# One subtraction over all channel chunks instead of sixteen, in a LayerNorm on eight cores

**Profile.** How to read it: one execution, slowest core, us unless ns; L and a number is a source line. 1 busy time by engine, 2 the same in 40 slices (tenths; PEclk the granted TensorE clock), 3 DMA queues, 4 the chain that set the end, 5 groups by cost and what they waited for, 6 DMA issues and landing times.

```text
span 1595.5 us, 15234 instructions; the slowest of 8 cores (1588.4 to 1595.5 us)
## 1 busy us (share of the span) xinstructions
PE 1148.3 (72%) x5480; PEld 472.8 (30%) x5480; DVE 490.4 (31%) x666; ACT 430.3 (27%) x776; POOL 23.2 (1%) x47
## 2 busy tenths in 40 slices
PE   0348744999963999947763876379998289996675
PEld 0023211444420444312322322134443034432232
DVE  0162144112248023251125222421222821424311
ACT  0334531221120100115544543112212111011454
POOL 0000000000000000000000000000000000000000
PEclk9969986999985999979976988689999589998898
DMA  9700000324220244270110000023242013430011
GB/s 148 173 1 0 1 1 0 64 56 80 49 44 1 54 79 80 53 188 1 53 53 1 1 0 0 1 40 64 55 80 40 13 31 75 80 70 10 0 53 53
DMA packets 14297, 73.65 MB, mean 46 GB/s; under 512 B 2576, under 2 KB 2576, under 8 KB 8720
## 3 DMA queue, kind: packets, MB, share of 16 engines
q0 software_dynamic: 6208, 55.58, 19.4%
q1 hardware_dynamic: 8016, 17.10, 3.1%
HBM read 119.86 MB, written 8.39 MB: 80 GB/s over the span
## 4 chain that ended last, share of the span: by engine, by line
PE 63%; DVE 16%; ACT 9%; issue 5%; DMA 4%; another core or an unknown queue 1%; DVEq 0%; ACTq 0%; POOL 0%; SPq 0%; POOLq 0%
PE pb L516 8%; PE pb L779 8%; PE pb L1061 7%; PE pb L833 7%; PE pb L1014 7%; PE pb L810 7%; PE pb L984 7%; ACT h L507 6%; PE pb L498 5%; DVE varb L396 3%; DVE hn L945 3%; DMA wslot<-ip_blob 3%; DMA y<-outb 2%; PE pb L470 1%; DVE hn L936 1%
## 5 line engine op out<-in xcount | busy, mean ns | idle before, releaser
L507 ACT ACTIVATE h<-pb,consts_sb 128x512 bf16<-128x512 f32 (+1 forms) x320 | 165.5, 621 | 119.7 <-PE pb L498 119.5
L516 PE MATMUL pb<-h,ffn_sb 128*128 128x512 bf16 (+1 forms) x640 | 127.1, 353 | 58.7 <-ACT h L507 58.7
L984 PE MATMUL pb<-hn,wslot 128*128 128x512 bf16 x512 | 126.4, 399 | 56.9 <-DVE hn L945 55.1
L779 PE MATMUL pb<-xn,wslot 128*128 128x512 bf16 (+1 forms) x768 | 135.4, 324 | 34.7 <-DVE xn L749 34.7
L498 PE MATMUL pb<-h,ffn_sb 128*128 128x512 bf16 (+1 forms) x640 | 136.9, 347 | 18.6 <-ACT h L507 8.8
L850 DVE SCALAR_TENSOR_TENSOR h<-pb,consts_sb,gate 128x512 bf16<-128x512 f32 x64 | 48.1, 751 | 293.9 <-PE pb L833 293.9
L1061 PE MATMUL pb<-h,wslot 128*128 128x512 bf16 x512 | 115.7, 380 | 2.1 <-DVE h L1025 2.1
L833 PE MATMUL pb<-ph,wslot 128*128 128x512 bf16 x512 | 116.0, 379 | 0.0
L810 PE MATMUL pb<-xn,wslot 128*128 128x512 bf16 x512 | 115.7, 379 | 0.0
L791 ACT CAST ph<-pb 128x512 bf16<-128x512 f32 (+1 forms) x96 | 43.7, 455 | 262.7 <-PE pb L779 262.6
L1014 PE MATMUL pb<-m,wslot 128*128 128x512 bf16 x512 | 110.8, 379 | 1.9 <-ACT m L994 1.9
(11 more groups left out here) (89 smaller groups left out, 951.5 us busy)
## 6 DMA issues: line engine op xcount, KB each, us to landing
wslot<-ip_blob POOLq DMA_DIRECT2D x16, 1536.0 KB, 11.9
wslot<-fc_blob POOLq DMA_DIRECT2D x8, 1024.0 KB, 8.4
wslot<-cp_blob POOLq DMA_DIRECT2D x8, 1024.0 KB, 8.8
wslot<-ow_blob POOLq DMA_DIRECT2D x8, 1024.0 KB, 8.5
y<-outb SPq DMA_DIRECT2D x32, 256.0 KB, 2.1
ffn_sb<-ffn_blob POOLq DMA_DIRECT2D x1, 5120.0 KB, 35.5
xcur_sb<-x SPq DMA_DIRECT2D x1, 4224.0 KB, 21.9
xcur_sb<-x SPq DMA_DIRECT2D x2, 2048.0 KB, 63.2
```

What stands on the lines that cost most here:

```text
L507: c2 = E.inc("s", s.activation(Hqb[:, mq * 512:mq * 512 + w], pt[bi][:, :w], AF.Gelu_apprx_tanh, bias=ccol("b1", m), scale=1.0))
L516: ii = t.matmul(pt[u2[mu]][:, :w], fftile("U2", k, mu), Hqb[:, kq * 512:kq * 512 + w], start=(qq == 0 and kq == 0), stop=(qq == 3 and kq = ...
L779: ii = t.matmul(pt[bi][:, :w], ws_tile(ci, "ip", ("Wh", k, ml)), xn[:, k * TH + tcol:k * TH + tcol + w], start=(k == 0), stop=(k == 7))
L984: ii = t.matmul(pt[bi][:, :w], ws_tile(ci, "fc", ("fc", m % 2, k)), hn[:, k * HT + t0o:k * HT + t0o + w], start=(k == 0), stop=(k == 15))
```

**Starting point.**

| what | value |
|---|---|
| time, median of 2 runs | 1595.26 us (1595.18 to 1595.33) |
| the profiled execution's own time | 1596.54 us |
| its span on the slowest core | 1595.5 us |
| PE busy | 1148.3 us (72%), 5480 matmuls |
| DVE busy | 490.4 us (31%), 666 instructions |
| ACT busy | 430.3 us (27%) |
| subtraction L936 | 64 instructions, 26.8 us busy |
| multiplication L945 | 64 instructions, 48.1 us busy |
| `fc` matmuls L984 | 512, 126.4 us busy, idle before them 56.9 us, of it 55.1 us for L945 |
| chain that ended last | L945 3% and L936 1% of the span |

**Computes.**

```python
h = jnp.transpose(conv, (0, 2, 1)) * gate
residual = h
hn = _layernorm(h, ln_g, ln_b)        # (h - mean) * rsqrt(var + eps) * g + b
m = jax.nn.silu(hn @ fc_w.T + fc_b) @ cproj_w.T + cproj_b
h = m + residual
return h @ out_w.T
```

**Change tried.** The subtraction is taken out of the loop over chunks. Each tile now has one subtraction over all 16 chunks, by three-dimensional views of `h` and `hn` and the mean row repeated with stride zero; both stand ahead of the loop. The loop keeps the 32 multiplications, its `E.dep` and `hn_ready`.

```diff
+                    for si, (tcol, w) in enumerate(OWN_TILES):
+                        t0o = tcol - HALO
+                        msl = mS if si == 0 else mS2
+                        bmsl = B["mS"] if si == 0 else B_xb3[0]
+                        E.r_wait("v", bmsl)
+                        E.r_wait("v", B_h)
+                        E.w_wait("v", B_hn)
+                        c2 = E.inc("v", v.tensor_tensor(
+                            hn_v(t0o, w), h_v(t0o, w),
+                            bc_ap(msl[:, 0:w], IC, w), ALU.subtract))
+                        E.note_r("v", bmsl, c2)
+                        E.note_r("v", B_h, c2)
+                        E.note_w("v", B_hn, c2)
                     hn_ready = [0] * IC
                     for k in range(IC):
                         for si, (tcol, w) in enumerate(OWN_TILES):
...
-                            E.r_wait("v", bmsl)
-                            E.r_wait("v", B_h)
-                            E.w_wait("v", B_hn)
-                            c2 = E.inc("v", v.tensor_tensor(
-                                hn[:, base:base + w], h[:, base:base + w],
-                                msl[:, 0:w], ALU.subtract))
-                            E.note_r("v", bmsl, c2)
-                            E.note_r("v", B_h, c2)
-                            E.note_w("v", B_hn, c2)
                             E.r_wait("v", brsl)
                             E.r_wait("v", B["consts"])
                             E.dep("v", B_hn)
```

More of the change, by code:

```diff
@@ L928, in build_nc @@
                             base = k * HT + t0o
-                            msl = mS if si == 0 else mS2
                             rsl = rS if si == 0 else rS2
-                            bmsl = B["mS"] if si == 0 else B_xb3[0]
                             brsl = B["rS"] if si == 0 else B_xb3[1]
-                            E.r_wait("v", bmsl)
-                            E.r_wait("v", B_h)
-                            E.w_wait("v", B_hn)
-                            c2 = E.inc("v", v.tensor_tensor(
-                                hn[:, base:base + w], h[:, base:base + w],
-                                msl[:, 0:w], ALU.subtract))
-                            E.note_r("v", bmsl, c2)
-                            E.note_r("v", B_h, c2)
-                            E.note_w("v", B_hn, c2)
                             E.r_wait("v", brsl)
```

**Forecast.** VectorE was taken to set the pace: per half 8.9 us of subtractions plus 27.2 us of multiplications make 36.1 us against 38.9, saving 2.8 us, 5.6 in all from 1595.26 us; forecast 1589.7 us, range 1586.5 to 1594.5.

**Outcome.** The kernel now needs 0.5% less time.

The changed kernel takes 1589.44 us (median of 12 runs) where the kernel before took 1598.48 us (median of 11 runs, the 2 shown ahead among them). The ratio of the two is 0.995 with a 95% interval of 0.9938 to 0.9962: faster by 0.5%, well clear of noise and within 2%. On 1595.26 us the ratio makes 8.0 us (6.1 to 9.9), where 5.6 us were forecast. The median of 1589.44 us lies closer to the forecast 1589.7 us than the forecast deserves: the two executions that it started from (1595.26 us) are among the fastest of the kernel before, whose median is 3.2 us higher, and the measured gain is 8.0 us and not 5.6.

The account below looks back on a forecast made before the run.

Parts of the forecast that it names:

- one subtraction over 16 chunks at 4.43 us: VectorE ahead of the multiplication loop: each merged subtraction over 8,192 elements takes 4.43 us, 8.9 us for both per half.
- The lost overlap: VectorE's 32 multiplications: each waits for the one before, 0.75 + 0.10 us, so 32 x 0.85 = 27.2 us per half.
- TensorE loses nothing by starting later: TensorE's first `fc` matmul comes some 8 us later, but its first group ends with the last chunk as before.
- The climb afterwards should cost the same: TensorE after the wait for `hn`: its clock already stands at 0.50, and the climb afterwards costs the same as before.
- The strongest case against the gain: VectorE's strided 16-chunk subtraction takes 6.0 us instead of 4.43: stage 39.2 us, time 1596 us; no separate chance given.

**Why the prediction was right, and what it left out.**

The main cause of the measured gain is that the two normalisation stages became shorter on VectorE, whose last multiplication releases TensorE's dense matmuls: 36.14 us instead of 38.9 us each. Cut out of the trace core by core, from VectorE's reciprocal ahead of the changed place to the next one behind it, the two pieces of the span that hold it fell by 3.09 and 2.93 us, 6.0 of the 8.0 us (6.1 to 9.9) that the ratio of 0.995 makes. Three runs show that this place sets the time. With the multiplications freed from waiting for one another, the stage fell to 30.15 us and the kernel to 0.9888 of the time before. With the change in one half alone, only that half's piece fell, by 3.1 us. With the large subtractions split up again, the pieces went back to within 0.15 us of those before.

**The forecast took one subtraction over 16 chunks at 4.43 us: right.** It took 4,422 ns. The three sizes, 419 ns for 512 elements, 2,292 ns for 4,096 and 4,422 ns for 8,192, lie on one line: 0.52 ns per element and some 150 ns on top (419 - 512 x 0.523 = 151). The Trainium skill, in "VectorE: DVE Perf Modes", section "The TRN2 errata — SBUF-src ops pay a fixed extra latency per instruction", says that a large tile pays the fixed latency once and many small tiles pay it each time, and gives about 150 cycles at 0.96 GHz for the fixed term, by estimate 156 ns. The durations here agree. But the fixed part doesn't come off the chain in full. Small subtractions without waits between them started every (10.82 - 0.42) / 31 = 0.335 us, though each took 0.42 us; they overlapped. Joining 32 of them into 2 shortened the stage by 38.58 - 36.14 = 2.4 us in the first half and by 38.20 - 36.14 = 2.1 us in the second, not by 30 x 0.15 = 4.5 us.

**The lost overlap costs part of the gain: right.** A multiplication now stands behind another that it waits for, and its pitch, the time from one start to the next, is 0.855 us, with 0.85 forecast. That the wait is the cause was measured: with one wait for the last subtraction in its place, the pitch was 0.663 us. The Trainium skill says on the same page, section "The DRAIN you can't avoid", that a semaphore after each of eight copies cost nothing in its measurement; here each wait between multiplications cost 0.855 - 0.663 = 0.19 us, and the measurement decides.

**Order alone is worth little: left unsaid, small.** With the subtractions moved ahead but still small, the stage was 38.58 us in the first half and 38.20 us in the second, 0.3 and 0.7 us less than before. So a tenth to a quarter of the 2.8 us comes from the new order, which also covers the wait for the second tile's mean and rstd; the two weren't told apart. Of it 0.15 us per half reached the span.

**TensorE loses nothing by starting later (8 us by the forecast, 7.3 us measured): right.** Its first group can't end before the last chunk in either kernel. What it does on the way is worth something, though: with the first group made to wait for all of `hn`, each half took 3.23 us more, which is 15 matmuls at 0.22 us.

**"The climb afterwards should cost the same": wrong, and the mis-sized term inside the trace.** The forecast put nothing for the time until TensorE's clock is back at 1.00. After the matmuls became dense the clock stood at 0.50 for 3.4 us before the change and for 2.8 us after it (core 1, first half; the first two rows are of the kernel before; after the length come busy time and count of PE, PEld, DVE, ACT and POOL, then the clock):

```profile
514.65:517.65 3.00, 3.00 (x8) 1.07 (x9) 0.00 (x0) 1.97 (x2) 0.00 (x0) 0.50 0.02 5
517.65:518.65 1.00, 1.00 (x5) 0.41 (x4) 0.00 (x0) 0.00 (x0) 0.00 (x0) 0.80 0.00 0
...
512.08:514.58 2.50, 2.50 (x6) 0.83 (x7) 0.00 (x0) 1.77 (x2) 0.00 (x0) 0.50 0.02 7
514.58:515.58 1.00, 1.00 (x5) 0.44 (x4) 0.00 (x0) 0.20 (x1) 0.00 (x0) 0.87 0.00 0
```

Counted from the end of the last multiplication, 0.15 us ahead of the dense matmuls, and as a mean over all eight cores, it was 3.59 us before and 2.94 us after in the first half, 3.31 and 2.97 us in the second. At half clock half of that is lost, so 0.33 and 0.17 us were gained. With the 2.77 us of the stage this makes 3.1 and 2.9 us, and the pieces fell by 3.09 and 2.93 us. The whole stretch at clock 0.50 began at nearly the same place of the program in all kernels, 2.1 to 2.8 us ahead of the reciprocal, and in both halves it lasted 54.61 us on all eight cores before and 51.20 us after: 3.41 us less, where the stage lost 2.77 us. It doesn't follow the stage closely. With small subtractions ahead of the loop, which made the stage 0.3 and 0.7 us shorter, it still lasted 54.61 us, and with the multiplications freed from waiting it lasted 47.79 us. So it isn't a gain that one can plan for: in the latter run 5.4 us of low clock lay behind the start of the dense matmuls, and they took 1.3 of 6.0 us back.

**The last 2 us stay open.** The spans of all cores, over many executions, tell two parts apart. The mean of the eight cores was 1590.8 us before (13 executions, standard deviation 0.5 us) and 1583.4 us after (11 executions, 0.6 us). That is 7.4 us less, of which the two pieces explain 6.0, so 1.4 us went outside the changed place. The other 0.7 us is the distance of the slowest core from the mean, 5.4 us before and 4.7 us after. The part outside the changed place was 1.5 us with the multiplications freed from waiting, 1.2 us with the first group made to wait for all of `hn`, 2.6 us with the change in one half, and nothing (-0.2 us) with small subtractions ahead of the loop. This is more than the scatter from one execution to the next. But the kernel before, built once more without any change, took 1592.0 us in the mean of two executions, 1.2 us more than the first build, so differences of this size also come with no change to the code. In the traces the parts of the span away from the change summed to 1127.1 and 1127.7 us in the two of the kernel before, to 1124.2 us after, and to 1123.7 to 1125.9 us in four other variants. On the cores of one execution a longer sum mostly goes with more time at the low clock. Between kernels it does so less well: 246 and 253 us of it in the two traces of before, 241 us after, but 250 us with the small subtractions, whose sum was 1125.9 us. What brings the last 2 us about was not shown.

The strongest case against the gain, that the strided subtraction over 16 chunks would need 6.0 us, didn't come: 16 runs of 512 elements, 1,024 apart, took 0.54 ns per element, and the subtraction over 8 runs 0.56 ns.

**What to carry to other kernels.**

Where VectorE's instructions lie on the path, cost them by their pitch in the chain and not by their busy time: here 9.3 us of busy time went, and the stages became only 5.5 us shorter. Before instructions are joined or moved, look at what will stand behind what, since a wait between neighbours costs each time: a multiplication and a subtraction of 0.75 and 0.42 us took 1.19 us as a pair before, and the multiplication alone still takes 0.855 us now. A wait on the last write of a whole buffer is worth checking first: replacing it by a wait on the write that is truly needed made this stage 6.0 us shorter per half, twice what the change gave, and 4.7 and 4.9 us of that reached the span.

**What the runs showed of the hardware that was not expected.**

- VectorE's instructions overlap at their ends when none waits for the one ahead: a multiplication of 0.75 us has a pitch of 0.663 us then and of 0.855 us with the wait, a subtraction of 0.42 us one of 0.335 us.
- The time that TensorE's clock stays at 0.50 after its matmuls become dense was 3.4 us before and 2.8 us after, 3.8 us with small subtractions ahead of the loop, 5.4 us with the multiplications freed from waiting and 2.8 us with the first group made to wait (first half), and in each kernel the same on all eight cores within 0.2 us. It depends on the program's timing here and isn't noise, and it can take back a fifth of a gain.
- The whole stretch at clock 0.50 around this stage had one of three lengths, 47.79, 51.20 or 54.61 us, on all eight cores and in both halves of the kernels traced, while the stage itself took 30.15, 36.14, 38.20, 38.58 or 38.9 us.
- Whether sparse matmuls (one of 0.59 us every 1.71 us) ran before the dense ones, or none at all, made no difference to the time at clock 0.50 behind the dense ones' start: 2.8 us in both.
